# Eight-core attention and expert kernel: the order of one output projection and of the router's single-column matmuls

## The diff under test

In iteration 1 the first half of the projection of block 0 moves from ahead of the transposes of block 1 to behind the scores, next to its second half. The router's projection of the last row (64 matmuls of one column, eight accumulation groups of eight) is cut in two: groups 0 to 3 run where all 64 ran, groups 4 to 7 behind the projection. The signal that the router's columns are done moves with the second half.

```diff
+            def project_last(t, half):
+
+                for m in range(4 * half, 4 * half + 4):
+                    for k in range(8):
+                        ins = eng.matmul(t[:, m:m + 1], WO[:, 1024 * k + 128 * m:1024 * k + 128 * (m + 1)],
+                                         rtb[:, 32 + k:33 + k], start=(k == 0), stop=(k == 7))
+                if half == 1:
+                    ins.then_inc(s["t_ps"], 1)
+
             def router(n):
...
                 elif n == 2:
                     eng.wait_ge(s["t"], T_AT["rt", 1] + 1)
-                    for m in range(8):
-                        for k in range(8):
-                            ins = eng.matmul(t[:, m:m + 1], WO[:, 1024 * k + 128 * m:1024 * k + 128 * (m + 1)],
-                                             rtb[:, 32 + k:33 + k], start=(k == 0), stop=(k == 7))
+                    project_last(t, 0)
+                    return
...
-                if i > 0:
+                if i > 1:
                     wo(i - 1, 0)
                 oT(i)
...
                 if i in (1, 2, 3):
                     router(2 * i)
+                if i == 1:
+                    wo(0, 0)
                 if i > 0:
                     wo(i - 1, 1)
-                else:
+                if i == 1:
+                    project_last(tb[T_AT["rt", 2] % 2], 1)
+                if i == 0:
                     router_out(0)
                     router_out(1)
```

## The computation

```python
# layer 0, attention part: x is (4, 4096, 1024)
q, k, v = x @ Wq.T, x @ Wk.T, x @ Wv.T          # 16 heads
qf, kf = feature_map(q), feature_map(k)         # 16 -> 256 products per head
o = chunk_linear_attn(qf, kf, v)                # causal, divided by z
x = layernorm(x + o @ Wo.T)
# feed-forward part, one expert per sequence
last = x[:, -1, :]
sel = argmax(gelu(last @ Wp1 + bp1) @ Wp2 + bp2)
h = gelu(x @ W1[sel] + b1[sel])
x = layernorm(x + 0.3 * ((h @ W2[sel] + b2[sel]) @ Wo2 + bo))
```

## The kernel as it stood

| what | value |
|---|---|
| time, median of 3 | 656.46 us |
| profiled execution's own time | 658.6 us |
| its span on the slowest core (core 0) | 656.7 us |
| spans of the 8 cores | 645.1 to 656.7 us |
| TensorE busy | 608.4 us (93%) |
| VectorE, ScalarE, GpSimd busy | 331.4, 305.4, 152.2 us |
| mean granted TensorE clock, core 0 and die medians | 0.964; 0.971 and 0.977 |

### Profiler output for the unedited kernel

One profiled execution on the slowest core, in us unless ns is written; L12 is line 12 of the kernel. 1 busy time (PEld: TensorE's weight loads), 2 busy tenths in 40 slices (PEclk: granted clock), 3 DMA queues, 4 the chain that ended last, 5 costly groups with the idle time before them and its releaser, 6 DMA issues.

```text
span 656.7 us, 12606 instructions; the slowest of 8 cores (645.1 to 656.7 us)
## 1 busy us (share of the span) xinstructions
PE 608.4 (93%) x4283; PEld 315.0 (48%) x4283; DVE 331.4 (50%) x754; ACT 305.4 (47%) x485; POOL 152.2 (23%) x210
## 2 busy tenths in 40 slices
PE   0699999999998899898999999999999999999994
PEld 0355555554454555565555444444444444444442
DVE  5188886898886646876877500061004300350016
ACT  0233333656657447787877445125313531353123
POOL 4001010421113222565656403131002200130000
PEclk9999999999999578898989999999999999999998
DMA  8963385223202101199956693010301112020003
GB/s 134 154 130 50 50 123 103 48 35 49 34 1 87 43 2 33 33 161 196 191 117 132 135 169 64 1 60 38 65 1 64 65 31 34 33 96 1 1 0 160
DMA packets 33293, 48.03 MB, mean 73 GB/s; under 512 B 19648, under 2 KB 19664, under 8 KB 32848
## 3 DMA queue, kind: packets, MB, share of 16 engines
q0 software_dynamic: 9136, 23.09, 22.4%
q1 hardware_dynamic: 24096, 24.15, 13.3%
HBM read 57.71 MB, written 8.39 MB: 101 GB/s over the span
## 4 chain that ended last, share of the span: by engine, by line
PE 77%; DVE 5%; ACT 5%; DMA 5%; issue 4%; DVEq 3%; POOL 0%; ACTq 0%; SPq 0%; POOLq 0%
PE p L679 17%; PE p L704 17%; PE p L428 13%; PE p L716 8%; PE p L393 6%; PE p L555 5%; DMA wproj<-xo 3%; PE p L443 2%; ACT qfT L811 2%; DMA xr<-xres 2%; DVEq L1003 1%; PE p L537 1%; PE p L526 1%; ACT att L824 1%; PE p L497 1%
## 5 line engine op out<-in xcount | busy, mean ns | idle before, releaser
L679 PE MATMUL p<-x1T,wproj 128*128 128x512 bf16 x512 | 111.5, 379 | 0.0
L704 PE MATMUL p<-wo_h,pre 128*128 128x512 bf16 x512 | 111.2, 379 | 0.0
L428 PE MATMUL p<-wproj 128*128 128x512 bf16 x480 | 108.7, 379 | 0.0
L1267 DVE SCALAR_TENSOR_TENSOR xr<-p,feat 128x1024 f32<-128x1024 f32 x8 | 9.8, 1224 | 190.9 <-PE p L716 190.9
L704 PEld LDWEIGHTS p<-wo_h,pre 128*128 128x128 bf16 x512 | 50.1, 98 | 60.4
L679 PEld LDWEIGHTS p<-x1T,wproj 128*128 128x128 bf16 x512 | 49.9, 98 | 60.8 <-issue 0.8
L428 PEld LDWEIGHTS p<-wproj 128*128 128x128 bf16 x480 | 46.8, 98 | 53.5
L915 ACT ACTIVATE wo_h<-p,cf 128x512 bf16<-128x512 f32 x64 | 42.7, 687 | 48.1 <-PE p L679 48.0
L924 ACT ACTIVATE xn<-p,cf 128x512 bf16<-128x512 f32 x32 | 22.0, 686 | 84.1 <-PE p L704 84.1
L1036 DVE TENSOR_TENSOR feat<-xn 128x2048 bf16<-128x2048 bf16 x47 | 60.6, 1290 | 0.8 <-issue 0.8
L738 ACT CAST vx<-p 128x512 bf16<-128x512 f32 x64 | 37.5, 590 | 48.7 <-PE p L428 48.7
(11 more groups left out here) (189 smaller groups left out, 789.4 us busy)
## 6 DMA issues: line engine op xcount, KB each, us to landing
xr<-xres SPq DMA_DIRECT2D x16, 512.0 KB
out<-qfT SPq DMA_DIRECT2D x15, 512.0 KB, 2.6
wproj<-xo POOLq DMA_DIRECT2D x16, 256.0 KB, 5.7
wproj<-xw POOLq DMA_DIRECT2D x16, 256.0 KB, 3.9
wproj<-wv POOLq DMA_DIRECT2D x4, 512.0 KB, 19.0
wo_h<-wo POOLq DMA_DIRECT2D x1, 2048.0 KB, 18.6
xn<-wo POOLq DMA_DIRECT2D x2, 1024.0 KB, 15.8
pre<-wk SPq DMA_DIRECT2D x4, 256.0 KB, 5.0
```

The lines of the kernel that those rows point to most:

```text
L428: ins = eng.matmul(vb[n % 3], x[:, 128 * k:128 * (k + 1)], wv3[:, k, 512 * w:512 * (w + 1)], start=(k == 0), stop=(k == 7))
L679: ins = eng.matmul(g, W1E[:, 2048 * k + 128 * ft:2048 * k + 128 * (ft + 1)], x1t3[:, k, :], start=(k == 0), stop=(k == 7))
L704: ins = eng.matmul(g, W2E[:, 1024 * f + 128 * dt:1024 * f + 128 * (dt + 1)], HSB[:, 512 * f:512 * (f + 1)], start=(f == 0), stop=(f == 15))
```

## A guess before measuring

The prediction took TensorE, running back to back, to bound this stage. Its terms summed to +2.2 us, partly absorbed by following iterations to about +1.3 us, giving 657.8 us with a range of 654.6 to 660.6 us.

## Measured

New time over old: 1.0041, so close to no change.

The changed kernel takes 659.48 us against 656.75 us (medians of ten runs each): 1.0041 times the kernel before, 95% interval 1.0022 to 1.0061. That is a loss of 2.7 us, small but clear of noise. In two of the changed kernel's ten executions (688.06 and 754.36 us), as in a few of the other kernels, the cores of one die ran at a lower clock; the ratios and the means over all executions leave these out while the medians hold all, and a ratio is not exactly the quotient of the two medians beside it.

A forecast was written before the change was run, and what follows sets the result against it.

The forecast's parts named there:

- The wait ahead of the transposes: Second iteration: with the projection's first eight matmuls gone, the transposes wait for VectorE's division after TensorE comes free, +0.7 us.
- The router's statistics matmul waits: Behind both projections only eight transposes (about 0.5 us) cover the roughly 1 us to the statistics matmul, +0.5 us.
- The residual and the output product behind it: Residual starts near 243.5 us or later, not 241.43; the third iteration's second output product waits for its bank, about +1 us.
- The clock: Sixteen matmuls in a row may lift TensorE's granted clock sooner or begin in a low stretch: -1.5 to +1.5 us, mean zero.
- The following iterations absorb a part: Short waits of the iterations after the change take up part of the +2.2 us sum, leaving about +1.3 us.

## Review

### Why the prediction was right on the time and wrong on the shares

The forecast was 657.8 us, a loss of about 1.3 us, in a range of 654.6 to 660.6 us, with no change beyond 0.5% as the likeliest case. Measured was 659.48 us against 656.75 us, a loss of 2.7 us or 0.41% (0.22 to 0.61). The time is in the range and the direction is right, but the forecast loss was half of the measured one, and its parts were wrong. That it came this close is in part luck: the waits were put 1.2 us too high, which made up for some of the 2.0 us that the clock cost and the forecast had at nothing, and the range of 6 us would have held almost any small effect.

**The main cause is TensorE's granted clock, set by where the first eight matmuls of the projection stand.** In the stretch from the query transposes of the second iteration to the third iteration's projection, the clock fell from 0.84 to 0.70 as a mean of the eight cores and the stretch grew from 12.61 to 15.60 us. Only 1.0 us of these 3.0 us is idle time. Before, the eight followed directly on the output products and the clock reached full speed within them or just behind them, on all eight cores. On core 4 they took about 2.1 us, and everything after them up to 255 us ran at 2.4 GHz. After, the transposes, the scores, the first router columns and most of the sixteen ran at 1.2 GHz, and the sixteen took 6.4 us on the same core. The place of the eight is the cause, shown both ways. With the projection in one piece alone and the router left whole, the two stretches up to the fourth iteration's projection grew by 2.5 us with 0.2 us more idle time, and the kernel took 1.0031 times the kernel before. With the router split and the eight back at their old place it took 656.37 us, beside 658.58 us for the changed kernel (core spans 650.3 and 652.3 us as means of all executions), at a clock of 0.88 in the stretch. With the first eight run twice, at the old place and again in the sixteen, the clock rose to 0.85 and the kernel took 658.33 us beside 658.58 us for the changed kernel, with eight matmuls more.

The Trainium skill, page "TensorE: Matmul & The Clock Gate", section "What's actually happening", puts it so: "the default state is throttled, and activity releases the throttle." The rows agree in part. In this stretch the clock rose in every trace during or right behind the 512-column matmuls. But on cores 2 and 4 of the kernel before it also rose for some 3 us one iteration earlier, near 214 us, where the work before it had at most 260 columns; so dense work is not the only thing that brings it back.

Point by point:

- *The wait ahead of the transposes, forecast +0.7 us.* It measured 0.72 us. The forecast left out that the 0.58 us wait ahead of the router's columns would go away. It did so because of the clock: at 1.2 GHz the transposes and scores take up the time of ScalarE's copy. With the eight back at their old place, and the clock up, the 0.58 us were back. With one piece alone the idle time rose by 0.2 us only.
- *The router's statistics matmul waits, forecast +0.5 us.* It measured 0.44 us.
- *The residual and the output product behind it, forecast about +1 us.* It measured 0.38 us. The residual began at 243.01 us and not at 243.5 us or later, and TensorE still had an output product and scores to run meanwhile. In all, the waits were forecast at 2.2 us; the three measured 1.5 us, and with the old wait gone the idle time rose by 1.0 us. With the router split alone, both of these waits were there and the kernel took 656.37 us beside 655.15 us, a ratio of 1.0012 whose interval includes 1.
- *The clock, forecast between -1.5 and +1.5 us with mean zero.* This is the step that failed: it costs 2.0 us in the first stretch. The forecast reasoned from core 0, where the clock was 0.62 between 238 and 242 us, and asked only what the sixteen would do. It did not ask what the first eight did where they stood: on that same core the clock was 0.50 in the four microseconds that they nearly filled and 0.93 in the next four. Core 0 also had less to lose than most, as its stretch was already 1.5 us longer than the mean of the eight. Of the eight cores of the kernel before, three had a dip like it (0.73 to 0.75 in the stretch) and five were at 0.87 to 0.95. What there was to lose showed most on those five.
- *The following iterations absorb a part.* They did not: the idle time in the next stretch was 0.89 us before and 0.84 us after, and its length 11.01 and 11.22 us.

The slowest core's trace alone would have hidden this: between the two profiled executions it grew from 656.7 to 657.8 us, by 1.1 us, while the mean of the eight core spans grew by 3.5 us (650.0 to 653.5), since the slowest core of before already had a low stretch there. The two edits do not add: split alone raised the mean core span by 1.3 us and one piece alone by 3.4 us, yet both together by 3.3 us. In one piece alone the low clock went on into the next stretch (0.86 there), with the split as well it was 0.96; why is open.

### What to carry to other kernels

Behind a stretch of narrow matmuls, look at the granted clock before moving a dense group. Here the clock rose in or right behind the first eight 512-column matmuls, and moving them behind waits and small pieces cost 2.0 us of lower clock. Where a trace shows the same, try the first dense group as early as its inputs allow. Read this from all the cores and not from the slowest one, which may already have the loss that a change would bring to the others. Splitting work around a dense group exposed what hung on its last piece (0.44 us for the router's sum, 0.38 us for the residual); keep the signal that a slow chain waits for ahead of the dense work.

### What the hardware showed that was not expected

A busy TensorE did not always raise the clock. The windows of core 0 in the kernel before, ahead of the projection:

```profile
222.00:226.00 4.00, 3.80 (x31) 2.32 (x30) 2.40 (x7) 2.11 (x4) 1.70 (x4) 0.50 0.00 0
226.00:230.00 4.00, 3.59 (x48) 2.44 (x49) 2.63 (x8) 2.13 (x5) 0.36 (x1) 0.50 0.00 0
```

TensorE was busy for 3.80 and 3.59 of 4 us with outputs of 65 to 260 columns, transposes and a few single columns, at 1.2 GHz throughout. Yet work of the same kinds, one iteration earlier on core 4 of the same kernel, was followed by a rise, with no 512-column matmul since before 204 us:

```profile
212.00:214.00 2.00, 2.00 (x29) 1.68 (x26) 1.06 (x3) 0.91 (x1) 0.00 (x0) 0.50 0.44 180
214.00:216.00 2.00, 0.97 (x15) 0.63 (x13) 1.41 (x4) 1.08 (x2) 0.58 (x1) 0.93 0.03 8
216.00:218.00 2.00, 1.21 (x21) 0.85 (x19) 1.78 (x5) 1.60 (x2) 1.24 (x2) 0.92 0.00 0
218.00:220.00 2.00, 2.00 (x19) 0.87 (x17) 0.86 (x5) 1.32 (x3) 1.04 (x2) 0.50 0.00 0
```

This happened on two of the eight cores (2 and 4), and on one each in the traces of one piece alone and of the split alone. What decides it is open.

Single-column matmuls hardly feel the clock: 64 of them took 1.74 us at a clock of 1.00 in the kernel before and 1.84 us at 0.50 with the projection in one piece alone, or 27 and 29 ns each. Eight matmuls of 512 columns took 1.89 us at 1.00 and 3.6 us at the low clock in the kernel before. The Trainium skill, page "TensorE: Matmul & The Clock Gate", section "Wait — 56ns, not 53.3ns?", states that start-to-start never drops below about 25 ns however few the columns are; these rows agree. Here, then, the low clock cost little while single columns ran in it and most while the sixteen dense matmuls did.

Added dense work was free in one place: eight more matmuls of 512 columns at the old place left the changed kernel's time where it was (658.33 beside 658.58 us).
